# A deformable-convolution block: another order for a layer's prologue, and four warm-up calls for six

### What is the reference?

```python
def deform_conv(x, off, w):
    py = arange(H) + DY + off[:, :, 0]; px = arange(W) + DX + off[:, :, 1]
    y0, x0 = floor(py), floor(px); wy, wx = py - y0, px - x0
    cols = corner(y0, x0, (1-wy)*(1-wx)) + corner(y0, x0+1, (1-wy)*wx) \
         + corner(y0+1, x0, wy*(1-wx)) + corner(y0+1, x0+1, wy*wx)
    return einsum('nckhw,ock->nohw', cols, w)
for l in (1, 2):
    off = make_offset(conv3x3(x, tm_w, tm_b), conv3x3(x, tr_w, tr_b))
    x = relu(batchnorm(deform_conv(x, off, dcn_w)) (+ residual in layer 2))
q, k, v = wq x + bq, wk x + bk, wv x + bv
out = gamma * (v @ softmax(q k)) + x
```

### Which lines change?

- `AHEAD` is asserted to be 2, and the loops over `range(1, AHEAD)` become calls for image 1.
- ACT: image 1's `relu_input` and `xt_copy` stay ahead of the hats; `z_copy(1)` goes behind `hats_top(0)`, `u_copy(1)` behind `hats_middle(0)`. The scaling of block 0 goes ahead of `hats_copy(0, 0)`. The copies of setups 1, 2 and 3 go between the hats' copies.
- DVE: after `bilinear_weights(0)` only image 1's `xt_copy` stays. The hats of group 0 and `corner_sums(0)` follow at once; `offsets(1)` stands behind `corner_sums(0)`, `positions` and `sample_rows` of image 1 behind `hats_first(1)`.
- PE: setups 1 to 3 go in between `turn_hats` and `spread_columns` of group 0; both dense taps' hats and `turn(0)` go ahead of the first `spread_rows`. The waits for XT's copies and for the setups go along.
- PE at the end of each layer: four warm-up calls instead of six.

```diff
@@ ACT
-                for n in range(1, AHEAD):
-                    relu_input(n)
-                    xt_copy(n)
-                    z_copy(n)
-                    u_copy(n)
-                if l == 0:
-                    for i in range(1, 4):
-                        setup(i)
...
+                relu_input(1)
+                xt_copy(1)
                 hats_top(0)
+                z_copy(1)
                 hats_middle(0)
-                hats_copy(0, 0)
-                column_copy(0, 0)
+                u_copy(1)
                 act.wait_ge(wgt_ready, l * N + 1)
                 scale(0, range(GTILES))
+                hats_copy(0, 0)
+                if l == 0:
+                    setup(1)
+                column_copy(0, 0)
+                if l == 0:
+                    setup(2)
                 hats_copy(0, 1)
+                if l == 0:
+                    setup(3)
                 column_copy(0, 1)
@@ DVE
                 bilinear_weights(0)
-                for n in range(1, AHEAD):
-                    xt_copy(n)
-                    offsets(n)
-                dve.wait_ge(off_ready, l * N + AHEAD)
-                positions(1, AHEAD)
-                sample_rows(1, AHEAD)
-                dve.wait_ge(wgt_ready, l * N + 1)
+                xt_copy(1)
...
                 hats_last(0)
+                dve.wait_ge(wgt_ready, l * N + 1)
                 corner_sums(0)
+                offsets(1)
                 for now in USED[0]:
                     product(*now)
                 corner_sums(1)
                 add_halves(1)
                 hats_first(1)
+                dve.wait_ge(off_ready, l * N + AHEAD)
+                positions(1, AHEAD)
+                sample_rows(1, AHEAD)
@@ PE
-                if l == 0:
-                    for i in range(1, 4):
-                        setup(i)
...
                 turn_hats(0, 0)
+                if l == 0:
+                    setup(1)
                 spread_columns(0, 0)
                 if l == 0:
-                    pe.wait_ge(setup_cp, 4)
+                    setup(2)
+                turn_hats(0, 1)
+                if l == 0:
+                    setup(3)
+                spread_columns(0, 1)
+                turn(0)
                 pe.wait_ge(xt_dve, l * N + AHEAD)
                 pe.wait_ge(xt_act, l * N + AHEAD)
                 for now in USED[0]:
                     spread_rows(*now)
-                turn_hats(0, 1)
-                spread_columns(0, 1)
-                turn(0)
                 for now in USED[1]:
                     spread_rows(*now)
+                if l == 0:
+                    pe.wait_ge(setup_cp, 4)
...
                 conv(NB - 1)
-                warm_up(6)
+                warm_up(4)
```

More of the change, by code:

```diff
@@ L271, in deform_resblock_attention @@
         AHEAD = 2
+        assert AHEAD == 2
         TURN_AT = {n: 2 + 2 * (n - AHEAD) for n in range(AHEAD, N)}
```

### What did one profiled run look like?

How to read it: one execution, slowest core, us unless ns; L and a number is a source line. 1 busy time by engine, 2 the same in 40 slices (tenths; PEclk the granted TensorE clock), 3 DMA queues, 4 the chain that set the end, 5 groups by cost and what they waited for, 6 DMA issues and landing times.

```text
span 787.4 us, 12252 instructions
## 1 busy us (share of the span) xinstructions
PE 718.4 (91%) x3379; PEld 439.9 (56%) x3379; DVE 590.4 (75%) x1605; ACT 514.4 (65%) x1285; POOL 462.3 (59%) x466
## 2 busy tenths in 40 slices
PE   7689999999889899949899999989898997899997
PEld 5455656555445445535466555545554542577786
DVE  4398879898778859469867999778775968677542
ACT  1387677787777767338776877777776755665332
POOL 3677777777777777067777777777777730000000
PEclk8589999999999999968999999999999999899999
DMA  5957866677777777176786676666777710000001
GB/s 185 309 166 233 258 196 200 200 209 201 205 203 205 206 210 196 52 214 179 236 264 201 198 203 200 195 204 204 202 204 210 203 53 0 1 1 28 1 27 55
DMA packets 55743, 132.22 MB, mean 168 GB/s; under 512 B 8399, under 2 KB 25072, under 8 KB 55676
## 3 DMA queue, kind: packets, MB, share of 16 engines
q0 software_dynamic: 35840, 117.47, 50.7%
q1 hardware_dynamic: 19820, 13.94, 5.6%
q10 hardware_dynamic: 16, 0.03, 0.0%
HBM read 120.86 MB, written 10.55 MB: 167 GB/s over the span
## 4 chain that ended last, share of the span: by engine, by line
PE 68%; DVE 11%; DMA 7%; ACT 6%; issue 5%; POOL 2%; DVEq 0%; SPq 0%; POOLq 0%; ACTq 0%
PE pair L1300 22%; PE pair L1313 9%; DMA G<-table,rowi 7%; PE bank L1439 5%; PE bank L1251 4%; PE bank L1253 4%; PE pair L1305 3%; PE pair L1286 3%; DVE V L892 2%; DVE U L892 2%; DVE nmax L1032 2%; POOL G L502 2%; PE bank L1120 2%; PE pair L1159 2%; PE pair L1421 2%
## 5 line engine op out<-in xcount | busy, mean ns | idle before, releaser
L502 POOL DMA_INDIRECT G<-table,rowi x448 | 454.4, 1014 | 174.2 <-issue 90.2
L1300 PE MATMUL pair<-ST,XT 128*128 128x512 f32 x512 | 246.5, 611 | 21.9 <-ACT CTD L629 21.9
L592 ACT ACTIVATE V<-G,wgt 128x128 f32<-128x128 f32 x448 | 178.8, 399 | 57.7 <-DMA G<-table,rowi 56.8
L594 ACT ACTIVATE U<-G,wgt 128x128 f32<-128x128 f32 x448 | 174.9, 390 | 0.0
L892 DVE SCALAR_TENSOR_TENSOR V<-G,wgt,V 128x128 f32<-128x128 f32 x448 | 155.4, 347 | 10.8 <-ACT U L594 10.8
L1300 PEld LDWEIGHTS pair<-ST,XT 128*128 128x128 f32 x512 | 98.1, 194 | 116.2 <-issue 69.6
L892 DVE SCALAR_TENSOR_TENSOR U<-G,wgt,U 128x128 f32<-128x128 f32 x448 | 155.8, 348 | 0.0
L942 DVE TENSOR_TENSOR ST<-pair,stacks 128x512 f32<-128x512 f32 x170 | 112.5, 684 | 54.1 <-PE pair L1286 53.0
L1313 PE MATMUL pair<-CT,dcn_T 128*128 128x512 f32 x224 | 115.4, 598 | 0.0
L651 ACT COPY CT<-bank 128x512 f32<-128x512 f32 x112 | 65.3, 583 | 57.5 <-PE bank L1253 45.1
L1251 PE MATMUL bank<-band,V 128*128 128x128 f32 x448 | 100.9, 276 | 0.6 <-ACT CT L651 0.6
(11 more groups left out here) (166 smaller groups left out, 734.7 us busy)
## 6 DMA issues: line engine op xcount, KB each, us to landing
table<-XT SPq DMA_DIRECT2D x16, 512.0 KB, 5.3
G<-table,rowi POOLq DMA_INDIRECT x448, 3.7
out_dram<-G SPq DMA_DIRECT2D x8, 256.0 KB, 2.0
X<-in_x_dram SPq DMA_DIRECT2D x3, 512.0 KB, 6.9
A<-in_L_conv_dcn_w_dram SPq DMA_DIRECT2D x2, 576.0 KB, 7.9
X<-in_x_dram SPq DMA_DIRECT2D x2, 256.0 KB, 2.9
table<-zeros SPq DMA_DIRECT2D x4, 16.0 KB, 2.0
qkv_nat<-in_L_conv_wv_dram SPq DMA_DIRECT2D x1, 64.0 KB
```

The lines of the kernel that those rows point to most:

```text
L502: pool.indirect_dma_start(G[:, i % UNITS, r, :], None, table(n).rearrange("r (e k) -> r e k", e=2), bass.IndirectOffsetOnAxis(rowi[:, at:a ...
L592: act.activation(V[:, i % V_RING, r, :], G[:, i % UNITS, r, 0:C], ACT.Copy, scale=wgt[:, tile:tile + 1, 0])
L594: act.activation(U[:, i % V_RING, r, :], G[:, i % UNITS, r, 3 * C:4 * C], ACT.Copy, scale=wgt[:, tile:tile + 1, 3]).then_inc(scaled[l], 1)
L1300: pe.matmul(dense_acc, XT[:, g // IGROUPS * TS + t, :], ST[:, all_y % ST_RING, :], start=(t == 0), stop=(t == QT - 1)).then_inc(dense_mm[l ...
```

### How long did it take before?

| | |
|---|---|
| runs | 787.93 us median, 785.04 to 788.89, 3 runs |
| profiled execution, its own time | 789.25 us |
| its span, first to last instruction | 787.4 us |
| mean granted TensorE clock | 0.950 of full speed |
| busy share | PE 91%, PE's weight load 56%, DVE 75%, ACT 65%, POOL 59% |
| chain that ended last | PE 68%, DVE 11%, DMA 7%, ACT 6%, issue 5%, POOL 2% |

### What was expected?

POOL's gather stream was taken to set each layer's end, with PE catching up behind it. Stall 2.10, layer 1's earlier first gather 0.95 and first projection 0.25 sum to 3.30: 787.93 to 784.6 us, range 783.0 to 786.2.

### Faster or slower?

The edit saved 0.50% of the run time.

The changed kernel takes 785.81 us (median of 21 runs), the kernel before 789.72 (21 runs beside them): a ratio of 0.9950, 95% interval 0.9937 to 0.9962, or 3.9 us less. Forecast were 3.30 us less; the forecast time of 784.6 had started from the first three runs' median, 787.93. The interval leaves out no change, though 0.50% is about the least that the prediction thought could be told from it.

A forecast was written before the change was run, and what follows sets the result against it.

The forecast's parts named there:

- POOL's stall goes: Layer 0, gather 16: POOL's 2.40 us wait for block 0's corner sums becomes the ordinary 0.30, gaining 2.10 us.
- the end moves one for one with POOL's stream: Both layers: the layer's end shifts as much as POOL's gathers do, unless DVE and PE hold POOL up.
- The setups' cover: Layer 0: three weight setups lie in PE's waits for ACT's hats copies; without that cover, up to 1.6 us.
- rival D: Layer 0: POOL's wait only moves to gather 20, so the layer gains nothing; 786.7 us, chance 0.05.
- rival B: DVE and PE late against POOL: removed wait returns at blocks 16 to 23, also in layer 1; 787.4 us, chance 0.16.
- PE and DVE in layer 0: Step 0's DVE products 1.2 to 3.9 us earlier; PE stream 3.9 earlier to 1.4 later, taken as no loss.
- PE and DVE late in layer 1: Layer 1: PE 2.5 to 6.2 us later against POOL, absorbed by idle time; loss 0 to 1.2, taken 0.
- The four calls: Layer ends: layer 1's first gather comes 0.95 us earlier, the first projection after layer 1 0.25 us earlier.
- Rival C: With fewer calls the clock falls in layer 1's prologue and at its end; 3.5 us slower, 791.4 us, chance 0.06.
- Rival A: Each layer's tail: PE's half-clock stretch goes, 1.7 us each, 3.4 more gained; 781.2 us, chance 0.17.

### Why was the prediction right?

The sum, 3.30 us, came near the 3.9 measured partly by luck: the order gave 4.6 where 2.10 was forecast, the calls 0.3 where 1.20 was, and the two misses have opposite signs. Neither is clear of its interval.

**POOL's stall goes: right, and mis-sized.** It was put at 2.10 us, the hole and no more. The order's whole share, measured alone, is 0.9942, 4.6 us with an interval from 2.1 to 7.1, and putting either half of it back costs 4.8 and 7.1 us for holes of 4.3 and 4.85. So a hole that comes of a late DVE is paid in full or more by the medians, and one made by holding POOL while DVE and PE are on time to some 0.7; the intervals of the two overlap. The traces say the same more clearly. From layer 0's first gather to its last it takes 294.35 and 297.18 us in the two profiles of the old order, 297.08 and 298.98 with either half of it back, 291.6 to 294.2 (mean 292.6) in the seven of the new order without a hole in the prologue, and 292.49, 293.08 and 294.09 with POOL held. In all fourteen the layer's last convolution ends 50.3 to 52.7 us behind gather 192. So "the end moves one for one with POOL's stream" holds; the step that was too simple is that the stream moves one for one with the hole. It took every gather at 0.95 us and left out that the gathers' own durations, 226.38 us in layer 0 before and not 224 times 0.95, answer to what DVE does beside them (last section). In layer 0 they add up to 225.9 to 227.9 us in the four profiles in which DVE came late, to 225.3 on the mean of the seven above. That is the right direction for the rest, with more scatter than difference; where all of the rest comes from stays open. Since a hole of 2.6 us put back costs nothing that can be seen, the 2.10 us are not shown to be the stall's own.

**The setups' cover: right for the change, too small for its loss.** They were costed at nothing as they lie in gaps in which PE waits for ACT's copies, and at up to 1.6 us without that cover. Their place decides over the whole gain: the run with the setups put back lost 4.8 us. Counted were ACT's copies; what was missed is DVE's queue, in which block 1's sums wait behind the products that the setups make late. That is rival D's place, gather 20, and rival B's mechanism, with a price neither had.

**PE and DVE in layer 0: earlier than forecast.** The loop's first product came 5.57 us earlier (41.58 for 47.15), where 1.2 to 3.9 was forecast, and the first convolution 3.10, inside its 3.9 earlier to 1.4 later. The prediction reckoned PE's turn of block 0 at half clock; the clock was at 1.00 from 31.5 to 41.8.

**PE and DVE late in layer 1: taken as 0, right.** Its first convolution came 2.76 us later against the first gather than before (31.13 and 28.37), as forecast (2.5 to 6.2), the idle time near 390 took it up, and undoing it changed nothing. (A single pair doesn't size it: the old order with four calls, whose clock fell early, had 31.68.) Starting PE 3.1 us earlier in layer 0 changed nothing either. So rival B didn't happen, and D neither: gather 20 had its sums in time.

**The four calls: right in the trace, smaller in the time.** From the start of the warm-up calls to layer 1's first gather it took 13.00 us where it was 13.88, 0.88 for a forecast 0.95; the first projection came 0.36 earlier for 0.25. But in three of eleven profiles the clock fell before the chain was over, and 0.2 to 0.5 us were left. What follows layer 1's last convolution scatters by 2 us between profiles (144.6 to 146.7 us to the end), more than the first projection's term. The time itself shows 0.3 us, with an interval that takes in the 1.20.

**Rival C** named the fall of the clock as the price of fewer calls, at a loss of 4.85 in the chain. With four calls the row indices of layer 1 were made at 1.00 from 324 to 335 (the changed kernel's stretches):

```profile
324.00:335.00 11.00, 7.85 (x62) 7.02 (x62) 5.39 (x26) 3.67 (x6) 1.73 (x2) 1.00 0.37 106
335.40:352.30 16.90, 10.62 (x45) 7.45 (x46) 7.37 (x19) 10.69 (x28) 12.99 (x13) 0.50 0.84 259
```

With two they were not, and the chain grew by 3.39. The Trainium skill, TensorE: Matmul & The Clock Gate, section Why this matters for your kernels, asks for no long idle gap between bursts of matmuls, lest the lower clock return; the gap that it warns of is longer than the 0.35 us left by four calls and the 2.06 us left by two. With two the clock fell all the same, so here the measurement decides, though no run tells whether the gap or the four passes fewer did it. With four the fall reached the last sums of image 0 in three of eleven profiles, 0.4 to 0.7 us of the 4.85, and in the run with six (13.70) it came just behind them: a small part of C, not its slower kernel.

**Rival A** had its condition but not its price. In layer 1 of the changed kernel's profile the last stretch at 0.50 lies at 553.9 to 557.1, and the tail runs at 1.00:

```profile
553.90:557.10 3.20, 3.20 (x5) 1.26 (x4) 1.52 (x6) 2.15 (x6) 2.52 (x3) 0.50 0.70 205
590.00:636.00 46.00, 44.69 (x159) 22.84 (x158) 34.35 (x94) 29.59 (x81) 29.69 (x30) 1.00 0.59 173
```

Layer 1's end still came 50.24 us behind its gather 192, against 50.62 before: 0.4 us, not 1.7. In the fastest profile (span 777.6) neither layer's tail has such a stretch, and the two ends come 50.45 and 50.19 behind.

### What carries over to other kernels?

When one engine issues a long row of work into a ring of buffers, look for the single hole in its row, and then list everything that stands ahead of the instruction that frees the buffer, on each engine's queue: here it took two moves together, and either alone left waits at the same block or the next ones. Then ask whether the row itself gets shorter by the hole: here it did not follow it one for one. PE's work that started 3.1 us earlier, ahead of later waits, was worth nothing here, however large it looks in the timeline. Of the warm-up work, what ran past the time at which its successor's input was ready could go, for 0.88 us in the trace that the time doesn't show; cutting well below that time cost 3.39 us in the chain.

### What was not expected of the hardware?

POOL's gathers take 0.95 us of their own, but some take up to 2.95, nearly always (193 of 195) with the ordinary 0.30 ahead of them. In the 14 profiles there are 195 of more than 1.45 us, and all 195 start inside an unbroken run of DVE instructions that read two tensors in SBUF (corner sums, hats, and short ones such as the first of `bilinear_weights`), and end 0.81 to 0.83 us behind that run. Such is gather 24 of the changed kernel, 48.54 to 51.48. DVE's timeline beside it:

```profile
48.40 0.35 DVE L889 SCALAR_TENSOR_TENSOR V<-G,wgt,V 128x128 f32<-128x128 f32 x1
48.66 0.35 DVE L889 SCALAR_TENSOR_TENSOR U<-G,wgt,U 128x128 f32<-128x128 f32 x1
...
49.97 0.69 DVE L926 TENSOR_TENSOR HP<-stacks,HP 128x512 bf16<-128x512 f32 x1
51.01 0.69 DVE L939 TENSOR_TENSOR ST<-pair,stacks 128x512 f32<-128x512 f32 x1 [0.35 <-PE pair L1285]
```

The run ends at 49.97 + 0.69 = 50.66, and the gather 0.82 later, at 51.48: as though its work began when the run let it. The Trainium skill, SBUF — State Buffer, section Who interferes with whom, says that a Vector instruction with two SBUF inputs contends with a GpSimd instruction that reads SBUF, and that the later one waits. These rows agree, but the hold lasts through a run of instructions and not one. The same section tells of a probe in which `tensor_tensor` did not stall DMAs, and infers that their issue needs another interface; here the rows differ, for the run that holds gather 24 ends with a TENSOR_TENSOR (49.97). And one thing is left over: in each profile 115 to 132 other gathers also start with more than 0.9 us of such a run before them and are not held. What tells the two kinds apart was not found. It matters here, for the long ones take 1.9 to 9.9 us above their ordinary 0.95 in a layer, and any change of when DVE works shuffles them (in one run, layer 0's gathers add up to 221.2 us with 2.1 of it, layer 1's to 227.6 with 9.9): much of the scatter between single profiles is theirs, and in layer 0 of the three runs with POOL held they account for the part of a hole that came back. Why a held POOL leaves fewer of them was not settled.
